# Second attention of a decoder block: the output product moved behind the value products, y2's sum behind the gate

## The edit

On TensorE the transpose of the ordered values of item d goes behind the value products of item c, and the output product of item d behind the logits of item r. On ScalarE the copy `valT` goes behind the exponentials. On VectorE the sums go ahead of the gate, and y2's sum with its moments behind it. Nothing is added or taken out.

```diff
--- before.py
+++ after.py
@@ -764,11 +764,6 @@
                     need(pe, "pos_done", q6 - 1)
                     counts(q6)
                     pe.matmul(ps[:, 7, P:P + E], tri[:, :], oh[:, q6, :], start=False, stop=True).then_inc(sem("rank_done"), 1)
-                if live(d):
-
-                    need_slot(pe, "vtm_in", d, par)
-                    need(pe, "y2_done", d - 1)
-                    pe.transpose(ps[:, 0, 0:P], vtm[:, par, :], ident[:, :]).then_inc(sem("valT_tr"), 1)
                 if live(c):
 
                     if c == 0:
@@ -789,10 +784,6 @@
                     need(pe, "x2_done", r)
                     need(pe, "x2T_ev", r - 1)
                     pe.transpose(ps[:, 1, 0:P], x2[:, r, 0:C], ident[:, :]).then_inc(sem("x2T_tr"), 1)
-                if live(d):
-
-                    need(pe, "valT_ev", d)
-                    pe.matmul(ps[:, 0, P:2 * P], valT[:, :], xwT[:, 3, :], start=True, stop=True).then_inc(sem("wo_done"), 1)
                 if live(c):
 
                     need_slot(pe, "vbd_in", c, par, 32)
@@ -804,6 +795,11 @@
                         vv = vbd[:, par, q * 2 * DK:(q + 2 * HP) * 2 * DK].rearrange("p (b f) -> p b f", b=2)
                         mm = pe.matmul(val[:, :, q * 2 * DK:(q + 4) * 2 * DK], pTB[:, q, :], vv[:, :, 0:8 * DK], start=True, stop=True)
                     mm.then_inc(sem("val_done"), 1)
+                if live(d):
+
+                    need_slot(pe, "vtm_in", d, par)
+                    need(pe, "y2_done", d - 1)
+                    pe.transpose(ps[:, 0, 0:P], vtm[:, par, :], ident[:, :]).then_inc(sem("valT_tr"), 1)
                 if live(r):
 
                     need(pe, "x2T_ev", r)
@@ -812,6 +808,10 @@
                     if r == 0:
                         pe.wait_ge(sem("wR_done"), 1)
                     pe.matmul(ps[:, 7, 0:E], x2T[:, :], wR[:, :], start=True, stop=True).then_inc(sem("logit_done"), 1)
+                if live(d):
+
+                    need(pe, "valT_ev", d)
+                    pe.matmul(ps[:, 0, P:2 * P], valT[:, :], xwT[:, 3, :], start=True, stop=True).then_inc(sem("wo_done"), 1)
 
             phase_a(ITEMS + 1, 1, between=lambda: phase_bc(1, 1))
             phase_bc(2, 0, between=lambda: phase_a(ITEMS + 2, 0))
@@ -998,9 +998,6 @@
                     need(act, "SB_done", s - 2, 2, 2)
                     act.activation(qr[:, par, :, :].rearrange("k h (r c) -> k h r c", c=CH),
                                    qk[:, par, 1, :, :].rearrange("k c (h r) -> k h r c", r=TOK), ACT.Copy).then_inc(sem("qr_done"), 1)
-                if live(d):
-                    need(act, "valT_tr", d)
-                    act.activation(valT[:, :], ps[:, 0, 0:P], ACT.Copy).then_inc(sem("valT_ev"), 1)
                 if live(r):
                     need(act, "y2c_done", r)
                     need(act, "ln2_rstd", r)
@@ -1023,6 +1020,9 @@
                         need(act, "pB_done", b, n + 1, 2)
                         need(act, "nB_done", b - 1, n + 1, 2)
                         act.activation(eB[:, heads, :], pB[:, heads, :], ACT.Exp).then_inc(sem("eB_done"), 1)
+                if live(d):
+                    need(act, "valT_tr", d)
+                    act.activation(valT[:, :], ps[:, 0, 0:P], ACT.Copy).then_inc(sem("valT_ev"), 1)
                 if live(r):
                     need(act, "gate", r, 2, 4)
                     need(act, "score_done", r - 1)
@@ -1319,14 +1319,10 @@
                     dve.tensor_reduce(out=posf[:, :], in_=orank[:, :], axis=AX.X, op=ALU.add).then_inc(sem("place"), 1)
                     need(dve, "place", q, 2, 2)
                     dve.tensor_copy(pos[:, q:q + 1], posf[:, :]).then_inc(sem("pos_done"), 1)
-                if live(d):
-                    need(dve, "x1o_done", d)
-                    need(dve, "y2c_done", d - 1)
-                    need(dve, "wo_done", d)
-                    dve.tensor_tensor(y2[:, :], ps[:, 0, P:2 * P], x1[:, at(d), :].rearrange("p o c -> p (o c)"), ALU.add).then_inc(sem("y2_done"), 1)
-                    moments(1, "ln2", d, y2[:, :])
                 if live(c):
                     values(c)
+                if live(b):
+                    sums(b)
                 if live(r):
 
                     need(dve, "logit_done", r)
@@ -1340,8 +1336,12 @@
                     dve.tensor_reduce(out=lpm[:, :], in_=lpri, axis=AX.X, op=ALU.max).then_inc(sem("gate"), 1)
                     need(dve, "gate", r, 4, 4)
                     dve.tensor_scalar(oh[:, r, :], lpri, lpm[:, 0:1], None, ALU.is_equal).then_inc(sem("oh_done"), 1)
-                if live(b):
-                    sums(b)
+                if live(d):
+                    need(dve, "x1o_done", d)
+                    need(dve, "y2c_done", d - 1)
+                    need(dve, "wo_done", d)
+                    dve.tensor_tensor(y2[:, :], ps[:, 0, P:2 * P], x1[:, at(d), :].rearrange("p o c -> p (o c)"), ALU.add).then_inc(sem("y2_done"), 1)
+                    moments(1, "ln2", d, y2[:, :])
                 if s == 4:
                     dve.wait_ge(sem("wgr_done"), 1)
                     dve.tensor_tensor(wR[:, :], ps[:, 7, 0:E], wg_r[:, :], ALU.mult).then_inc(sem("wR_done"), 1)
```

## The computation

```python
x = _layernorm(x + _L0_attn_ref(x, ...))
# second attention, H = 16 heads of DK = 8; reshape without a transpose
Q = (q @ wq.T + bq).reshape(b, H, S, DK)         # K, V likewise, from ctx
attn = softmax(Q @ K.T * NORM + mask) * mask
val = (attn @ V).reshape(b, S, -1)
x = _layernorm(x + val @ wo.T + bo)
# gate of the feed-forward layer
logits = (x @ w_red) @ wg_n.T
gates = softmax(logits, axis=1)
scores, idx = max(gates, axis=1), argmax(gates, axis=1)
```

## Where the time went without the edit

| | |
|---|---|
| median of 3 runs | 266.85 us (266.68 to 267.27) |
| the profiled execution's own time | 266.73 us |
| its span in the profile | 264.8 us |
| TensorE matmul (PE) | 223.0 us, 84% of the span |
| weight load (PEld) | 161.2 us, 61% |
| VectorE (DVE) | 167.1 us, 63% |
| ScalarE (ACT) | 113.0 us, 43% |
| GpSimd (POOL) | 102.4 us, 39% |
| mean granted clock of TensorE | 0.864 of full speed |

### Its profile

How to read it: one execution, slowest core, us unless ns; L and a number is a source line. 1 busy time by engine, 2 the same in 40 slices (tenths; PEclk the granted TensorE clock), 3 DMA queues, 4 the chain that set the end, 5 groups by cost and what they waited for, 6 DMA issues and landing times.

```text
span 264.8 us, 4842 instructions
## 1 busy us (share of the span) xinstructions
PE 223.0 (84%) x1683; PEld 161.2 (61%) x1683; DVE 167.1 (63%) x455; ACT 113.0 (43%) x255; POOL 102.4 (39%) x108
## 2 busy tenths in 40 slices
PE   7869997999999998989886998959877258999930
PEld 3764665574848393845575897949777133686620
DVE  1655839384848496777768866986966533075650
ACT  2110332445363635443959448574443222365400
POOL 7001030303030303030349169576894332137575
PEclk9988999999999999999986775975956855699995
DMA  5852802321412331299095599996312201630000
GB/s 163 277 223 52 312 12 56 108 50 61 173 62 88 123 132 66 89 218 118 19 132 59 88 87 201 88 83 47 39 24 30 32 11 39 171 85 25 24 21 2
DMA packets 73913, 24.44 MB, mean 92 GB/s; under 512 B 61929, under 2 KB 70568, under 8 KB 73762
## 3 DMA queue, kind: packets, MB, share of 16 engines
q1 hardware_dynamic: 71554, 21.40, 40.1%
q0 software_dynamic: 864, 1.33, 1.7%
q10 hardware_dynamic: 1472, 1.41, 1.6%
HBM read 13.78 MB, written 10.53 MB: 92 GB/s over the span
## 4 chain that ended last, share of the span: by engine, by line
PE 54%; DVE 13%; DMA 10%; issue 9%; POOL 8%; ACT 3%; SPq 2%; POOLq 0%; ACTq 0%; DVEq 0%
PE ps L620 6%; PE ps L805 6%; PE ps L650 5%; PE ps L664 4%; PE ps L609 4%; DMA wo<-in_wo 3%; DMA o_scr<-vn 3%; DVE zs L1231 3%; PE ps L640 3%; DMA vtm<-o_scr 2%; POOL nA L493 2%; PE ps L834 2%; PE ps L893 2%; POOL nB L521 2%; PE ps L868 2%
## 5 line engine op out<-in xcount | busy, mean ns | idle before, releaser
L493 POOL TENSOR_TENSOR nA<-eA,iA 128x1024 f32<-128x1024 f32 x8 | 15.5, 1934 | 83.2 <-DVE iA L1189 83.2
L620 PE MATMUL ps<-mT,xTa 128*64 128x512 f32 x128 | 29.2, 597 | 3.7 <-DVE zs L1231 3.7
L965 ACT ACTIVATE Zs<-ps 128x512 f32<-128x512 f32 x32 | 18.8, 596 | 28.3 <-PE ps L620 28.3
L609 PE MATMUL ps<-xTa,gT 128*128 128x128 f32 x224 | 26.4, 276 | 0.0
L609 PEld LDWEIGHTS ps<-xTa,gT 128*128 128x128 f32 x224 | 25.6, 192 | 1.0 <-issue 1.0
L805 PE MATMUL ps<-vbd,pT 128*128 128x128 f32 x128 | 24.4, 370 | 0.5 <-ACT pT L1012 0.4
L805 PEld LDWEIGHTS ps<-vbd,pT 128*128 128x128 f32 x128 | 23.5, 283 | 0.9 <-issue 0.8
L511 POOL TENSOR_TENSOR pA<-sB,mB 128x512 f32<-128x512 f32 x16 | 16.8, 1050 | 17.0 <-DVE mB L1288 17.0
L1247 DVE TENSOR_REDUCE mA<-ps 128x16 f32<-128x1024 f32 x8 | 9.8, 1224 | 17.1 <-PE ps L650 15.1
L521 POOL TENSOR_TENSOR nB<-eA,mk 128x512 f32<-128x512 f32 x16 | 20.3, 1291 | 0.1
L620 PEld LDWEIGHTS ps<-mT,xTa 128*64 128x64 f32 x128 | 9.3, 136 | 18.0 <-issue 13.5
(11 more groups left out here) (200 smaller groups left out, 453.2 us busy)
## 6 DMA issues: line engine op xcount, KB each, us to landing
bkt<-xt SPq DMA_DIRECT2D x8, 520.0 KB, 3.6
qk_scr<-qk SPq DMA_DIRECT2D x8, 384.0 KB, 2.4
qk<-qk_scr SPq DMA_DIRECT2D x16, 192.0 KB, 5.0
w<-in_w SPq DMA_DIRECT2D x1, 2048.0 KB
xt<-in_c_fill SPq DMA_DIRECT2D x1, 975.0 KB, 5.9
wq<-in_wq SPq DMA_DIRECT2D x2, 258.0 KB, 3.7
wk<-in_wk ACTq DMA_DIRECT2D x2, 256.0 KB, 3.5
xTa<-in_xT SPq DMA_DIRECT2D x2, 256.0 KB, 4.1
```

What stands on the lines that cost most here:

```text
L493: pool.tensor_tensor(nA[:, par, :].rearrange("p (h k) -> p h k", k=SEQ), eA[:, :, :], over(iA[:, :], SEQ), ALU.mult).then_inc(sem("nA_done ...
L609: mm = pe.matmul(ps[:, q, (h % 4) * P:(h % 4 + 1) * P], gT[:, h, :], xTa[:, i, :], start=True, stop=True)
L620: mm = pe.matmul(ps[w * SEQ:(w + 1) * SEQ, k, :], xTa[:, j, b * SEQ:(b + 1) * SEQ], mT[:, w, n * 4:(n + 1) * 4, :], start=True, stop=True)
L965: act.activation(Zs[:, b, g:g + 4, :].rearrange("p g e -> p (g e)"), bank((q + 2) % 4), ACT.Copy).then_inc(sem("Z_ev"), 1)
```

## Measured

Run time went up by 4.2%.

The changed kernel took 278.31 us (median of 6 runs, 277.30 to 279.17), the kernel before in the same rounds 267.06 us (265.90 to 270.26). The ratio is 1.0425, with a 95% interval of 1.0391 to 1.0459: 11 us slower.

The account below looks back on a forecast made before the run. It took the in-order queues, not one engine, as the bound. A new loop through y2 and x2, about 2 us over four stages, and about 1.4 us in the tail led to 270.0 us, range 267.4 to 272.8.

Parts of the forecast that it names:

- No engine as the bound: Second attention: no single engine bounds it, the in-order queues do; value products of successive items start 8.15 us apart.
- The loop: From one item's value normalization to the next: 3.08 + 2.56 + 0.60 = 6.24 us, then value products, 8.5 to 9.9 us.
- What is left of it: Four stages in which y2 feeds x2: loop costs 1.4 to 6.9 us; overlap and earlier start should leave about 2.
- The stage ahead of the loop: Transpose, ScalarE copy and output product no longer ahead of the value products, which may start some 0.3 us a stage earlier.
- The value products' time: Value products on TensorE in the second attention: 3.63 us in one stage and 2.25 us in the next, by granted clock.
- The tail: Behind the last value products: x2 of the item before the last ends about 8.7 us after; y2's last sum 1.4 later.
- The way to the other side: TensorE at full clock: two 3.63 us value products at 2.25 pay back 2.8 us, about 265.8 us; chance of faster 0.11.
- The share of the parts: Moved transpose, copy and output product gain some 0.3 us a stage; y2's place behind sums and gate makes the loop.

## Review

### Why the prediction was right on the side and wrong on the size

The main cause: the change closes a one-stage loop, in which each item's value products wait, through VectorE's queue, for the item before. Value normalization, sums, gate, y2 and moments, y2c, x2, then the transpose of x2 or the first copy pT, and the value products follow each other in the chain of waits with nothing beside them, 10.01 to 10.08 us a stage in four stages running, where the kernel before had 8.15 to 9.07. These four stages lost 6.57 us, the stage ahead of them 1.90, and the tail behind the last value products another 3.56; all began 0.32 us earlier, which makes 11.71 us, against 11.6 between the two spans. Two cuts show the loop. With x2 taken out of the way of the value products and all else as changed, four stages in line took 8.88 us each and the kernel 271.90 us; with the row sums alone moved back behind y2, 8.70 us each and 273.39 us, and the chain of waits crossed two stages again. Part of these gains came from value products at a higher clock: 1.49 and 1.73 us over the four stages.

- **No engine as the bound, not so in every stage.** The prediction began by saying that no single engine bounds these stages. In two of the five before the change TensorE was busy 7.08 of 7.15 and 8.27 of 8.27 us, and after it 8.68 of 9.05 us of the first.
- **The loop, right in kind.** The prediction added normalization, gate and sums, y2 to x2, and the first copy pT to 6.24 us, and the value products of 2.25 or 3.63 us to that: 8.5 to 9.9 us. Measured: 6.33 us and 3.75 us, 10.08, a little above.
- **What is left of it, wrong: this is the step that failed.** It took 1.4 to 6.9 us for four stages and then said that overlap and an earlier start should leave about 2. It gave no row for that. Those four stages lost 6.57 us (40.24 against 33.67). In the chain of waits from 170 to 210 us no link overlaps another, and the head start (the value products began 0.32 us earlier at 161.03) is gone by the next round, which began at 170.08 against 168.50.
- **The stage ahead of the loop, put at nothing.** It was to gain some 0.3 us from the moved transpose and output product; it lost 1.90 us (9.05 against 7.15). This is not the loop: the chain goes through TensorE's queue there, with the moved pieces now standing ahead of the scores and the granted clock at 0.50 to the end of the stage, where it had risen to 1.00 behind the value products before.
- **The value products' time, mis-sized.** The forecast of 2 us left room for them at 2.25 us in some stages. They took 3.71 or 3.75 in all five, where the kernel before had 2.02 and 1.95 in two of them: 3.73 of the 6.57 us in the four stages, the other 2.84 being the longer way between them. Before, their length hardly showed in the stage: three stages in line took 8.27, 8.18 and 8.15 us with value products of 3.63, 1.95 and 3.63 us. In the loop it counts in full: with spare matmuls added to the change, and the clock at 1.0 through a whole stage, that stage took 8.35 us, less than the 10.08 by the 1.73 us that the value products lost, and close to the old 8.15.
- **The tail, right in kind, mis-sized.** That x2 and the gate of earlier items would outlast the transfer was so: the last ordered values were transposed behind the x2 of the item before, at 223.60, and no transfer is in the chain. That x2 ended 9.21 us behind the value products, where 8.7 was put. From the end of the last value products to y2's last sum it is 11.81 us, 9.76 before: 2.05 us where 1.4 was forecast. The other 1.51 us of the tail are the last value products themselves, 3.76 us against 2.25.
- **The way to the other side, not taken.** That TensorE would be granted the full clock in the value products, and pay back 2.8 us, needed just that clock. It went the other way: 3.71 us or more in all of them.
- **The share of the parts, not seen.** The prediction credited the moved transpose and output product with 0.3 us a stage and charged y2's place with the loss. Measured, the moves on VectorE alone take 278.41 us and the moves on TensorE and ScalarE alone 278.33 us, each about as much as both. If y2 stays ahead of the normalization, the late output product holds up y2, the normalization, the gate and the transposes of nB (the attention weights), also 10.07 us a stage in two stages. The costs do not add up; the chains of these runs go by one loop at a time.

What stays open: how much a given order costs within 2 us. With the sums alone moved ahead of the gate in the kernel before, the ways between value products grew by 1.86 us over five stages, and yet the kernel took 268.00 us, ratio 1.0111 (0.9981 to 1.0241), because its value products stood at the full clock more often. Why the clock falls where it does was not settled; with the change the mean granted clock was 0.832 to 0.844 in all six runs.

### What to carry to other kernels

When work is moved behind something in an in-order queue, follow every value that it makes until it comes back to the same place one stage later. If it comes back, add up the links, and take nothing off for overlap unless a row shows it: here the links make 10.0 us (6.24, and 3.75 for the value products), the stage took 10.08, and the 2 us that were forecast for four stages came out at 6.57. A chain that crosses two stages can have slack that hides a link: 1.5 us of sums cost 0.4 us a stage in the kernel before, and value products of 1.95 or 3.63 us left the stage at 8.2. And where TensorE's clock has two levels, price the loop at the low one too: the value products took 3.75 us there and 2.02 at the full clock.

### What the hardware showed beyond that

In the loop TensorE was busy 8.92 of 10.08 us and still had the full clock for a third of the time only (183.85 to 187.20 us), and not in the value products. The scores, 32 matmuls of 48x64, take the same at either clock: in the first row, of the kernel before, the granted clock was 0.50 (181.30 to 183.30), in the second, of the kernel after, 1.00.

```profile
181.36 1.95 PE L756 MATMUL ps<-qk,qr 48*64 48x64 bf16 x32
```

```profile
184.80 1.93 PE L756 MATMUL ps<-qk,qr 48*64 48x64 bf16 x32
```

The value products take 3.75 us at 0.50 and 2.02 us at 1.00; the transposes of nB took 1.94 us in a stretch at 0.52 and 1.07 at 1.00. So stages of even length can fall into a rhythm: in four stages running the clock was at 0.50 to 0.53 in the value products and at 0.99 to 1.00 behind them, through the output product and the scores, of which the scores gained nothing by it. With ten spare matmuls in each stage it stood at 1.00 through one whole stage, which took 1.73 us less, and at a mean of 0.80 and 0.89 in the two behind it. The Trainium skill's page "TensorE: Matmul & The Clock Gate", Part 1, says that the throttled state of 1.2 GHz is the default, that activity releases it, and that 2.4 GHz is the other of its two states. The trace agrees: 0.50 in the stretch from 180.09 to 183.85 us, in which TensorE was busy throughout, and 1.00 in the one behind it.
